# A recurrent block on eight cores: the copy of the turned expert mix put ahead of the gate split, and gate weights loaded ahead of projection weights

### What is the reference?

```python
xn = layernorm(x)                                   # x: (1, 1024, 512)
# branch 1: a state space layer, 128 heads of 64, 8 groups
proj = xn @ in_proj_w.T                             # gate 8192 | heads, B, C 10240 | dt 128
gate, hBC, dt = split(proj)
hBC = silu(causal_conv4(hBC) + conv_b)              # per channel, 4 taps
hs, B, C = split(hBC)
dt = softplus(dt + dt_bias)
y = scan(hs, B, C, exp(-exp(A_log) * dt)) + D * hs  # in chunks of 128 tokens
xg = y * silu(gate)
s = (group_rms_norm(xg) * norm_weight) @ out_proj_w.T
# branch 2: base product plus a mix of 8 low-rank experts
combine = top2_softmax(xn @ W_router.T)
h = einsum('nd,erd->ner', xn, A_stack) * combine[..., None]
g = silu(xn @ W_base.T + b_base + 2 * einsum('ner,eor->no', h, B_stack))
out = x + s * g
```

### What was edited?

ScalarE's copy of the turned expert mix is put ahead of the first half of the split, in step 1. In every step from 2 on, the gate piece is loaded ahead of the projection piece; steps 0 and 1 keep their order. Three small late tables (the norm weights, the base bias, the experts' second factors) are loaded one piece later, behind the base weights.

```diff
 def items_of_step(q):
-    return ([("hs", q)] if live(q) else []) + ([("gate", gate_at(q))] if gate_at(q) is not None else []) + \
-        ([("out", q - 2)] if live(q - 2) else [])
+    hs = [("hs", q)] if live(q) else []
+    gate = [("gate", gate_at(q))] if gate_at(q) is not None else []
+    return (hs + gate if q < 2 else gate + hs) + ([("out", q - 2)] if live(q - 2) else [])
...
             for n in range(RING, len(ITEMS)):
                 load(n)
-                if n == RING + 2:
+                if n == RING + 3:
                     sp.dma_start(nw_t[:], norm_t).then_inc(late_in, 16)
                     sp.dma_start(bias_row[:], b_base.to_broadcast([P, D])).then_inc(late_in, 16)
                     sp.dma_start(lora_b[:], w_lora_b).then_inc(late_in, 16)
...
-                    if jj < 2:
-                        high_half(act, q + AHEAD + 1, jj)
                     if q == 1 and jj == 0:
                         act.wait_ge(mix_turned, 1)
                         act.activation(s.hmix_t[:], OWN[:, 0:P], ACT.Copy).then_inc(mix_copied, 1)
+                    if jj < 2:
+                        high_half(act, q + AHEAD + 1, jj)
```

### What did one profiled run look like?

One profiled execution on the slowest core, in us unless ns is written; L12 is line 12 of the kernel. 1 busy time (PEld: TensorE's weight loads), 2 busy tenths in 40 slices (PEclk: granted clock), 3 DMA queues, 4 the chain that ended last, 5 costly groups with the idle time before them and its releaser, 6 DMA issues.

```text
span 245.2 us, 3734 instructions; the slowest of 8 cores (241.2 to 245.2 us)
## 1 busy us (share of the span) xinstructions
PE 224.2 (91%) x1258; PEld 173.5 (71%) x1258; DVE 158.5 (65%) x417; ACT 122.2 (50%) x210; POOL 106.5 (43%) x104
## 2 busy tenths in 40 slices
PE   7799999941999999999989899999999999998991
PEld 7688696630977777778778577777777777776770
DVE  3399788960284938775684665657393848668752
ACT  2674776331327777464361545548355555435420
POOL 6605208700636263650450992847384476040120
PEclk9999999998599999999999999999999999999998
DMA  5999999999629597959393686988979799790001
GB/s 124 310 316 330 318 314 302 311 274 373 235 51 301 155 297 249 305 184 286 131 294 162 231 281 208 310 275 257 299 286 303 277 306 303 263 338 11 4 4 51
DMA packets 10263, 59.02 MB, mean 241 GB/s; under 512 B 1862, under 2 KB 2398, under 8 KB 3454
## 3 DMA queue, kind: packets, MB, share of 16 engines
q1 hardware_dynamic: 9614, 57.95, 73.3%
q0 software_dynamic: 624, 0.77, 1.0%
HBM read 57.73 MB, written 0.66 MB: 238 GB/s over the span
## 4 chain that ended last, share of the span: by engine, by line
PE 48%; DMA 22%; issue 14%; DVE 5%; POOL 5%; ACT 3%; SPq 1%; ACTq 0%; DVEq 0%; POOLq 0%
PE bank L1060 20%; DMA ring<-in_w_gate 19%; PE bank L1122 9%; PE bank L1072 4%; DMA ring<-in_w_bc 3%; POOL g_lo L423 3%; PE bank L1112 3%; DVE acc L704 3%; PE bank L1079 2%; PE bank L1081 2%; PE bank L1080 2%; PE bank L1141 2%; PE bank L1151 2%; POOL y L560 2%; PE bank L1200 1%
## 5 line engine op out<-in xcount | busy, mean ns | idle before, releaser
L704 DVE SCALAR_TENSOR_TENSOR acc<-bank,taps,acc 128x128 f32<-128x128 f32 (+2 forms) x240 | 85.9, 358 | 55.0 <-ACT acc L578 48.0
L1060 PEld LDWEIGHTS bank<-xt,ring 128*128 128x128 f32 x640 | 84.0, 192 | 17.0 <-issue 13.7
L1060 PE MATMUL bank<-xt,ring 128*128 128x132 f32 (+2 forms) x640 | 88.9, 286 | 2.5 <-DVE acc L704 1.6
L578 ACT ACTIVATE acc<-bank,taps 128x128 f32<-128x128 f32 (+2 forms) x80 | 36.5, 459 | 57.0 <-PE bank L1060 56.6
L423 POOL TENSOR_TENSOR g_lo<-ring,g_hi 128x1024 fp32r<-128x1024 f32 x24 | 56.4, 2371 | 8.8 <-ACT g_hi L416 8.8
L560 POOL TENSOR_TENSOR y<-y,sgate 128x512 f32<-128x512 f32 x15 | 19.0, 1267 | 88.7 <-DVE y L904 66.8
L1122 PE MATMUL bank<-ring,yt 128*128 128x512 f32 x112 | 52.6, 592 | 0.0
L416 ACT ACTIVATE g_hi<-ring 128x1024 fp32r<-128x1024 f32 x24 | 25.2, 1051 | 28.8 <-DMA ring<-in_w_gate 28.8
L1122 PEld LDWEIGHTS bank<-ring,yt 128*128 128x128 f32 x112 | 19.5, 190 | 13.6 <-issue 13.4
L1079 PE MATMUL bank<-g_hi,x_hi 128*128 128x512 f32 x48 | 21.1, 440 | 1.7 <-issue 1.6
L1072 PE MATMUL bank<-ring,xt 128*128 128x512 f32 x40 | 18.5, 598 | 2.2 <-DMA ring<-in_w_base 1.8
(11 more groups left out here) (183 smaller groups left out, 229.9 us busy)
## 6 DMA issues: line engine op xcount, KB each, us to landing
ring<-in_w_gate SPq DMA_DIRECT2D x16, 1024.0 KB, 7.1
ring<-in_w_hs SPq DMA_DIRECT2D x16, 1024.0 KB, 12.0
ring<-in_w SPq DMA_DIRECT2D x16, 1024.0 KB, 10.2
ring<-in_w_bc SPq DMA_DIRECT2D x4, 1024.0 KB, 16.4
ring<-in_w_base SPq DMA_DIRECT2D x1, 1024.0 KB, 26.0
wra_s<-in_w_ra SPq DMA_DIRECT2D x1, 272.0 KB, 15.4
xs<-in_x_win SPq DMA_DIRECT2D x1, 256.0 KB, 3.2
wdt_s<-in_w_dt SPq DMA_DIRECT2D x1, 256.0 KB, 4.8
```

The lines of the kernel that those rows point to most:

```text
L578: act.activation(acc_slot(s, t), tile_bank(s, t)[:, HALO:HALO + reach(t) + CH], ACT.Identity, bias=s.taps[:, t, KC:NTAP], scale=s.taps[:, ...
L704: dve.scalar_tensor_tensor(out=a, in0=tile_bank(s, t)[:, older:older + reach(t) + CH], scalar=s.taps[:, t, k:k + 1], in1=a, op0=ALU.mult, ...
L1060: mm = pe.matmul(tile_bank(s, t)[:, 0:width], w[:, k, jj * P:(jj + 1) * P], s.xt[:, k, WIN - width:WIN], start=(k == 0), stop=(k == KD - 1))
```

### How long did it take before?

| what | value |
|---|---|
| time, median of 3 | 246.84 us |
| profiled execution, its own time | 246.97 us |
| its span, slowest core (core 6) | 245.2 us |
| spans of the eight cores | 241.2 to 245.2 us |
| busy: TensorE, VectorE, ScalarE, GpSimd | 224.2, 158.5, 122.2, 106.5 us |
| moved by DMA | 59.02 MB, 241 GB/s over the span |
| ScalarE's split (L416) waits for gate loads | 28.8 us |

### What was predicted before the run?

TensorE was taken to bound the kernel from step 2 on and to wait for others in steps 0 and 1. Gains of 5.5, 2.3 and 1 us, less 0.5, make 8.3 us off 246.84: 238.5 us, range 236.5 to 241.5.

### Faster or slower?

Run time went down by 4.1%.

The kernel takes 236.68 us after the change (median of four runs, 236.26 to 237.33) against 246.88 us before (four runs, 246.15 to 247.51): 10.2 us less, a ratio of 0.959, interval 0.9555 to 0.9625.

A forecast was written before the change was run, and what follows sets the result against it.

The forecast's parts named there:

- The wait for the copy, 5.5 us, goes: Before the first turn of the convolved heads: TensorE's longest wait, 5.5 us for ScalarE's copy, goes with the swap.
- The clock holds, 2.3 us: Behind the wait for the copy TensorE runs at half clock; without the idle stretch the clock holds, gaining 2.3 us.
- The base weights come earlier, 1.0 us of the 1.8: TensorE waits 1.8 us for the base weights; loaded ahead of the late tables, they gain 1 us of that.
- The split's load lands 3 us earlier, near 57 us: Split's load lands some 3 us earlier, near 57 instead of 60.4, and the taps behind it come early enough for TensorE.
- 0.5 us is given back to waits in steps 2 to 4: The DMA has less slack once TensorE starts step 2 earlier; 0.5 us is lost to waits in steps 2 to 4.
- Later steps hardly change: In later steps gate loads come a slot earlier, sparing ScalarE waits that cost TensorE nothing; hardly any change in time.

### Why was the prediction right, and where its sum was off?

The main cause: in step 1 ScalarE's short copy of the expert mix stood behind its split of a gate piece (the rounding copy of the weights), which waited for its load, and TensorE's turn of the first quad waited for that copy, 2.6 to 7.8 us, 5.1 on the mean of eight cores. With the copy ahead of the split and the split's weights ahead of others in the queue, the turn starts at 53.4 us instead of 60.5, mean of eight cores, and the first product with split weights at 62.4 instead of 71.6. That is 9.2 us of the 9.5 us by which the mean span fell; the time of the slowest core fell by 10.2, from 246.88 to 236.68 us. Forecast were 238.5 us, with a range from 236.5, so the result came in only 0.2 us above the lower end.

- **The wait for the copy, 5.5 us, goes.** Right: it is not among the waits after the change. But the copy's move alone does not yield it in full: with that alone, two cores at full clock gained 4.7 us, where 5.5 us of wait and 2.3 us of clock would be 7.8. TensorE then ran into the convolution's taps behind the late split (1.32 us) and a copy behind them (0.72), or into the base weights (4.7 us on one core). With the loads' new order alone these two cores gained 3.7 us, with TensorE still 3.36 and 2.9 us at the copy and its clock still fallen.
- **The clock holds, 2.3 us.** Right and shown. Before, the granted clock fell to 0.50, the lower of the two levels (1.2 GHz of 2.4), inside the idle stretch and on core 6 stayed there until about 66 us; when 44 useless turns filled the wait, the clock stayed at 1.00 and the work behind it took 4.83 us instead of 7.08, the same 4.83 us as after the change. The Trainium skill, page "TensorE: Matmul & The Clock Gate", Part 1, says that an idle array falls to 1.2 GHz and that activity releases it; the trace agrees, with 0.50 behind the wait and 1.00 with the wait filled. The prediction also set 1.11 us for four turns at half clock beside 0.44, which is only the piece of such turns that lies on the chain; their full length at full clock is 0.60. The sum did not use it.
- **The base weights come earlier, 1.0 us of the 1.8.** Too small: none of the 1.8 us is left on that core, nor of the 1.3 to 3.4 us or 0.9 us that four others had. The new place of the late tables is the likely cause, as it is the only edit that changes what is loaded ahead of the base weights. In the profiles with it, none of the twelve cores at full clock waits for them (eight with the whole change, two with the loads' new order alone, two with the swap in step 2 only); with the tables in their old place five of eight do in the kernel before, and one of two with the copy moved alone. No run at full clock had the tables' place as its only difference: together with the copy it gave nothing over the copy alone, at a lower clock where this wait did not occur.
- **The split's load lands 3 us earlier, near 57 us.** Right in size: the split starts 3.5 us earlier on the mean of the eight cores, at 55.7 us (54.3 to 57.3) instead of 59.2 (57.4 to 60.4). That the taps behind it then come early enough held on six cores, where the first product with split weights comes 8.7 to 8.8 us behind the turn. It failed on core 1, the slowest, whose load landed last, at 57.3 us: TensorE waited 0.54 us for the taps and 0.72 us for a copy behind them, and the way took 10.5 us.
- **0.5 us is given back to waits in steps 2 to 4.** On the mean of the cores nothing was given back; from the first product with split weights to the end 0.3 us more was gained. Only the slowest core after gave time back, and more: its way from the first quad's turn to the next took 12.2 us where most took 10.2.
- **Later steps hardly change: the gate pieces' earlier place only spares ScalarE waits that cost TensorE nothing.** This is the step that missed. With the gate piece loaded first in step 2 only, two cores at full clock took 2.2 us more than with the whole change, some half a microsecond of which may be the other chip. Once TensorE starts step 2 some 9 us earlier, the queue is still behind: the gate piece of step 3 landed at 68.9 us instead of 64.9, ScalarE stood 4.8 us at it, the taps behind it came late, and that step took 14.4 us instead of 11.5. From the next quad on, the old order was as quick as the new one on these cores. Nor were ScalarE's waits for gate loads (28.8 us before on core 6) quite free in the kernel before: on cores 5 and 6 they made several later steps 0.2 to 0.7 us longer, and 0.9 and 1.3 us were gained there. Which edit removed these is not shown.

The sum was 8.3 us and was made for core 6, the slowest before. Its span fell by 12.1 us (245.2 to 233.1): 5.5 for the copy, 1.8 for the base weights, 2.25 for the clock, 0.8 because TensorE reached the turn of the expert mix at 51.28 us instead of 52.11 (cause not looked at), 1.3 behind the first product with split weights, and 0.4 at the edges of the two waits. After the change another core, with a late load, sets the time. That the total came within 1.9 us of the 10.2 is in part luck: the sum was 3.8 us short on its own core, and the change of the slowest core hid half of that.

### What carries over to other kernels?

When an engine works in order, look for short operations that others wait for and that stand behind one that waits for a load: moving one ahead cost nothing here. A wait of several microseconds on TensorE can cost more than its length, here 2.25 us more for 5.5, and this shows in the granted clock behind it. After such a wait is removed, ask which load comes due earlier than before: the old order of loads in one step, once TensorE came to it 9 us earlier, cost that step 2.9 us and two cores about 2 us of their gain. And add a sum up for more than the slowest core, since the slowest core can change: one gained 12.1 us here and the kernel 10.2.

### What was not expected of the hardware?

On the first of the other chips, in the profile of the kernel with only the copy moved, cores 2 and 3 of one die and all four of the other ran at a granted clock of 0.81 from about 18 to 177 us, while cores 0 and 1 were at 1.00, but for core 1's stretch at 0.50 behind its wait; the spans of the six were 255.5 to 256.4 us against 236.3 and 240.4.

The Trainium skill, "TensorE: Matmul & The Clock Gate", Part 1, describes a limit at 13/16 of the clock (0.81) that takes a whole die once three of its cores run dense products. The level agrees with the trace; that the whole die takes it does not, since two cores of one die kept 1.00 and two did not.

A core at 0.81 can find its loads there. With only the loads' order changed and the copy still behind the split, none of the six such cores shows a wait of TensorE for the copy or for the base weights, where two cores at full clock waited 3.36 and 2.9 us for the copy.
